# Two graph-attention layers: the weights' split by other engines and at other times, two heads' scores from sums W·a, and one comparison for two groups' destination rows

## The edit

The 16 pieces of the second layer's weights (network 0) and the 24 of network 1's first layer are split in the counting blocks, six in each of the first seven (four in the last of them): SP loads and stores, ACT makes the high half in one instruction instead of two, DVE makes the low half. The 32 pieces of network 1's second layer are split by ACT and DVE between the chunks of network 1's heads, SP loading and storing. POOL subtracts no more of these 72.

The scores of network 1 no longer come from its features: DVE sums W·a over each piece of 512 columns (48 sums, two or three pieces in each tile of network 0's second features) into eight columns `v1`, split into halves; TensorE multiplies x by them, 18 products of four columns for a tile and two heads, once between the tiles of the norm and once between the features of network 1's first head. One transposition serves two heads. The maxima of the first head stand between its features, and the first chunk of sums between its weights.

The destination one-hot rows of a step's two groups come from one comparison of two tensors, instead of two comparisons with a scalar each.

```diff
 # one-hot rows (DVE)
                     for k in range(GRP):
                         nc.vector.tensor_scalar(oh_src[:, slot * GRP + k, :], node_iota, edge_cols[...], None, ALU.is_equal)
-                        last = nc.vector.tensor_scalar(oh_dst[:, slot * GRP + k, :], node_iota[:, b * P:(b + 1) * P],
-                                                       edge_cols[:, bass.ds(g * GRP + k + 256, 1)], None,
-                                                       ALU.is_equal)
+                    last = nc.vector.tensor_tensor(
+                        oh_dst[:, bass.ds(slot * GRP, GRP), :],
+                        node_iota[:, b * P:(b + 1) * P].unsqueeze(1).to_broadcast([128, GRP, P]),
+                        edge_cols[:, bass.ds(g * GRP + 256, GRP)].unsqueeze(2).to_broadcast([128, GRP, P]), ALU.is_equal)
 # placing of the split
-        N_EARLY = 30
-        EARLY = [range(N_EARLY * t // T, N_EARLY * (t + 1) // T) for t in range(T)]
-        LATE = [range(N_EARLY + N_LATE * g // HA, N_EARLY + N_LATE * (g + 1) // HA) for g in range(HA)]
+        N_A = N_W2A + HB * KF
+        SLOTS_A = 6
+        BATCH = [range(min(N_A, SLOTS_A * b), min(N_A, SLOTS_A * (b + 1))) for b in range(T)]
+        V_SLOTS = 4
+        V_STEP = [range(24 * t // T, 24 * (t + 1) // T) for t in range(T)]
+        LATE = [range(N_A + 2 * i, N_A + 2 * i + 2) for i in range(KB)]
+        LATE_AT = [LATE[i + 2] if i + 2 < KB else range(0) for i in range(KB)]
 # ACT, high halves
             def split_jobs(jobs):
                 for m in jobs:
...
-                    high_piece(NW0 + m, wsp(m)[0:rows, 0, 0:w], stage[0:rows, m % 2, 0:w])
+                    view, halves, _, _ = job(m)
+                    halves_free(act, m)
+                    piece_in(act, m)
+                    nc.scalar.activation(halves[:, 0], view, ACT.Copy, scale=W_SCALE).then_inc(job_hi, 1)
 # DVE, low halves (POOL: gone), and the sums W·a
+            def split_jobs(jobs):
+                for m in jobs:
+                    view, halves, _, _ = job(m)
+                    dve.wait_ge(job_hi, m + 1)
+                    nc.vector.scalar_tensor_tensor(out=halves[:, 1], in0=view, scalar=W_SCALE, in1=halves[:, 0],
+                                                   op0=ALU.mult, op1=ALU.subtract).then_inc(job_lo, 1)
+            def weight_sums(js):
+                for j in js:
+                    k, i = j // KF, j // (2 * KF)
...
+                    for a in range(2):
+                        nc.vector.tensor_tensor_reduce(out=junk_v[:, a], in0=v_piece[:, j % V_SLOTS, :],
+                                                       in1=v_row[k % 2][:, a, :], scale=W_SCALE, scalar=0.0,
+                                                       op0=ALU.mult, op1=ALU.add,
+                                                       accum_out=v1_f[:, k, a, j % KF:j % KF + 1]).then_inc(v_sum, 1)
...
             for b in range(T):
                 one_hots(b, lo, hi)
                 x_low(b)
                 if b >= 1:
+                    split_jobs(BATCH[b - 1])
                     scores_0(b - 1)
 # PE, scores of two heads
+            def pair_scores(i, t, out):
+                terms = [(j, lx, lv) for j in range(KF) for lx, lv in ((0, 0), (0, 1), (1, 0))]
+                for j, lx, lv in terms:
+                    last = nc.tensor.matmul(out, xt[:, t % 2, lx, j, :], v1[:, j, lv, i, :],
+                                            start=(j, lx, lv) == terms[0], stop=(j, lx, lv) == terms[-1])
+                last.then_inc(al1_done, 1)
             def turn_y(d):
                 turn_x(T + d, ytile[0:P, d % 2, :], lambda: pe.wait_ge(y_done, d + 1))
+                if d >= 1:
+                    pair_scores(0, d - 1, PS[0:P, 7, 300:304])
 # PE, network 1
             for t in range(T):
                 head_features(0, t)
-            head_scores(0)
-            for t in range(3):
-                head_features(1, t)
-            turn_m(G1)
-            for t in range(3, T + 5):
+                if t == 0:
+                    pe.wait_ge(al1_used, T)
+                    turn_scores(G1, 2, 2)
+                pair_scores(1, t, PS[0:P, t % 2, 0:4])
+            head_features(1, 0)
+            turn_scores(G1 + 2, 2, 2)
+            turn_m(G1, 3)
+            for t in range(1, T + 5):
                 if t < T:
                     head_features(1, t)
                 if t >= 5:
                     chunk(0, -1, t - 5)
-            head_scores(1)
+                    chunk(0, 0, t - 5)
 # DVE, network 1
             def head_low(k, t):
                 nc.vector.scalar_tensor_tensor(out=hh[0:P, k % 2, 1, t, :], in0=acc, ...)
-                scores(n, G1 + k, t, junk_head, acc, arow1)
...
-            for t in range(T):
+            for t in range(3):
                 head_low(0, t)
-            for t in range(2):
-                head_low(1, t)
-            maxima(G1)
-            weights_of(G1, lambda t: head_low(1, t + 2) if t + 2 < T else None)
+            maxima(G1, between)      # between: the low halves of five more tiles, two splits
+            head_low(0, 8)
+            head_low(0, 9)
+            split_jobs(LATE[1])
+            head_low(1, 0)
+            weights_of(G1, lambda t: head_low(1, t + 1) if t + 1 < T else None)
```

More of the change, by code:

```diff
@@ L193, in gnn_kernel @@
         w_scaled = sem("w_scaled")
+        v_sum = sem("v_sum")
+        v1_ready = sem("v1_ready")
+        al1_done = sem("al1_done")
+        al1_used = sem("al1_used")
         w_hi = sem("w_hi")
         w_lo = sem("w_lo")
-        ws_stored = [sem(f"ws_stored{i}") for i in range(2)]
+        job_in = [sem(f"job_in{i}") for i in range(6)]
+        job_hi = sem("job_hi")
+        job_lo = sem("job_lo")
+        job_stored = [sem(f"job_stored{i}") for i in range(6)]
+        late_in = [sem(f"late_in{i}") for i in range(2)]
+        late_stored = [sem(f"late_stored{i}") for i in range(2)]
+        v_in = [sem(f"v_in{i}") for i in range(4)]
         w2_in = sem("w2_in")
@@ L201, in gnn_kernel @@
         arow_used = sem("arow_used")
+        v_row_in = [sem(f"v_row_in{i}") for i in range(2)]
         al_sum = sem("al_sum")
@@ new lines, in gnn_kernel @@
+        halves_a = [hl_out[:, i, 0:1024].rearrange("p (l n) -> p l n", l=2) for i in range(2)]
+        halves_a += [zb[:, :].bitcast(F16)[:, i * 1024:(i + 1) * 1024].rearrange("p (l n) -> p l n", l=2) for i in range(2)]
+        halves_a += [nomask[:, 8 + i, 0:1024].bitcast(F16).rearrange("p (l n) -> p l n", l=2) for i in range(2)]
+        halves_b = arow1[:, :, :].rearrange("p a n -> p (a n)").bitcast(F16).rearrange("p (s l n) -> p s l n", s=2, l=2)
+        v_piece = hreg[:, 0:V_SLOTS * 512].rearrange("p (s n) -> p s n", n=512)
@@ new lines, in gnn_kernel, with job, piece_in @@
+        v_row = [arow1, stage]
+        def job(m):
+            rows, w, ap, to = JOBS[m]
+            if m < N_A:
+                return stage_a[0:rows, m % SLOTS_A, 0:w], halves_a[m % SLOTS_A][0:rows, :, 0:w], ap, to
+            return stage[0:rows, m % 2, 0:w], halves_b[0:rows, m % 2, :, 0:w], ap, to
+        def piece_in(eng, m):
+            if m < N_A:
+                eng.wait_ge(job_in[m % SLOTS_A], 16 * (m // SLOTS_A + 1))
+            else:
+                eng.wait_ge(late_in[m % 2], 16 * ((m - N_A) // 2 + 1))
@@ L282, in gnn_kernel, with halves_free, jobs_stored @@
+        def halves_free(eng, m):
+            if m >= N_A + 2:
+                eng.wait_ge(late_stored[m % 2], 16 * ((m - N_A) // 2))
+            elif SLOTS_A <= m < N_A:
+                eng.wait_ge(job_stored[m % SLOTS_A], 16 * (m // SLOTS_A))
+        def jobs_stored(eng):
+            for i in range(SLOTS_A):
+                eng.wait_ge(job_stored[i], 16 * len(range(i, N_A, SLOTS_A)))
         LAG = 3
@@ L334, in load_piece @@
                     pool.wait_ge(w_lo, n - 1)
[L335 to L339, removed]
+                pool.dma_start(stage[:, n % 2, 0:FH], w1_0[n // 2 * 128:(n // 2 + 1) * 128, n % 2 * FH:(n % 2 + 1) * FH]).then_inc(w_in[n % 2], 16)
             def low_piece(n):
                 pool.wait_ge(w_hi, n + 1)
[L344 to L356, removed]
+                hi, lo = [w1a[:, n // 2, l, n % 2 * FH:(n % 2 + 1) * FH] for l in range(2)]
+                nc.gpsimd.tensor_tensor(lo, stage[:, n % 2, 0:FH], hi, ALU.subtract).then_inc(w_lo, 1)
+                if n + 2 < NW0:
                     load_piece(n + 2)
-            def split_io(jobs):
-                for m in jobs:
-                    low_piece(NW0 + m)
             def load_w1b(k):
@@ L517, in store_turned, with load_job, job_io, load_late @@
                 sp.dma_start(x1t[d], xt[:, d % 2].rearrange("p l k n -> p (l k n)")).then_inc(yt_stored[d % 2], 16)
+            def load_job(m):
+                if m >= SLOTS_A:
+                    sp.wait_ge(job_lo, m - SLOTS_A + 1)
+                view, _, ap, _ = job(m)
+                sp.dma_start(view, ap).then_inc(job_in[m % SLOTS_A], 16)
+            def job_io(jobs):
```

(136 more changed lines are left out.)

140 lines of the change are left out of this document (66 added, 74 removed).

## What the kernel has to compute

```python
def gat_layer(x, src, dst, W, a_src, a_dst, b, heads, d_out, concat):
    h = (x @ W).reshape(N, heads, d_out)
    as_n = jnp.einsum('nhd,hd->nh', h, a_src)
    ad_n = jnp.einsum('nhd,hd->nh', h, a_dst)
    e = leaky_relu(as_n[src] + ad_n[dst], 0.2)
    ex = jnp.exp(e - segment_max(e, dst)[dst])
    alpha = ex / (segment_sum(ex, dst)[dst] + 1e-16)
    out = segment_sum(alpha[:, :, None] * h[src], dst)
    return (out.reshape(N, -1) if concat else out.mean(axis=1)) + b

# network 0: 8 heads of 96, then 1 head of 768; network 1: 4 heads of 512, then 1 head of 768
# loops are added to the edges of network 1
x = layernorm(x + network0(x, src, dst))
x = layernorm(x + network1(x, src, dst))
```

## The kernel as it stood

| what | value |
|---|---|
| three runs | 1905.57, 1909.84, 1903.74 us; median 1905.57 us |
| the profiled execution, span | 1908.0 us |
| busy: PE, PEld | 1429.9 us (75%), 959.6 us (50%) |
| busy: DVE, ACT, POOL | 1262.3 us (66%), 610.0 us (32%), 267.2 us (14%) |
| counting and first features, about 28 to 252 us | PE 187.3, DVE 178.3, ACT 96.2, POOL 87.1 us busy |
| eight heads of the first layer, 252 to 690 us | PE 211.9, DVE 381.9, ACT 178.1, POOL 98.8 us busy |
| second layer of network 0: features, 690 to 798 us | PE 83.1, DVE 47.8 us busy |
| its sums and norm, 905 to 1002 us | PE 78.0, DVE 52.3 us busy |
| network 1 up to the end of its first weights, 1002 to 1168 us | PE 116.1, DVE 98.2, ACT 40.4 us busy |
| its four heads, 1168 to 1560 us | PE 353.5, DVE 264.9, ACT 152.1 us busy |
| its second layer, 1560 to 1908 us | PE 302.8, DVE 143.6 us busy |

### One profiled run, no edit

The page is one execution under the profiler, slowest core; times in us unless marked ns, Lnnn a source line. Parts: engine busy times, 40 slices in busy tenths (PEclk is TensorE's granted clock), DMA queues, the critical chain, the costliest instruction groups (busy, mean ns, idle before and its releaser), DMA issues.

```text
span 1908.0 us, 20513 instructions
## 1 busy us (share of the span) xinstructions
PE 1429.9 (75%) x7193; PEld 959.6 (50%) x7193; DVE 1262.3 (66%) x1864; ACT 610.0 (32%) x781; POOL 267.2 (14%) x382
## 2 busy tenths in 40 slices
PE   6898804544566556977879369989989696999597
PEld 3666602222333324866755235545545254888486
DVE  7788739999899864269554595685784921113784
ACT  3345513444345343015011142442442521000420
POOL 7133421223211230000001010010000000000000
PEclk9999957776777677988989788999999698999799
DMA  3123333223222133111443221423422348111032
GB/s 88 39 60 89 102 86 94 90 91 100 69 75 62 55 105 68 41 50 34 120 145 103 74 93 26 80 80 71 77 59 55 88 37 149 65 65 44 1 85 86
DMA packets 86283, 142.99 MB, mean 75 GB/s; under 512 B 62626, under 2 KB 62938, under 8 KB 83484
## 3 DMA queue, kind: packets, MB, share of 16 engines
q0 software_dynamic: 21040, 93.42, 17.0%
q1 hardware_dynamic: 65160, 48.45, 11.7%
HBM read 101.12 MB, written 40.72 MB: 74 GB/s over the span
## 4 chain that ended last, share of the span: by engine, by line
PE 48%; DVE 29%; issue 7%; DMA 6%; ACT 6%; DVEq 1%; POOL 1%; ACTq 0%; POOLq 0%
PE PS L596 12%; PE PS L778 10%; DVE ring L1253 9%; PE PS L851 8%; PE PS L599 6%; PE PS L696 6%; DVE ring L1300 4%; DVE ring L1315 4%; DVE areg L1315 3%; PE PS L637 2%; DMA h1s<-hl_out 2%; DVE hl_out L1388 2%; DVE areg L1322 2%; ACT areg L996 1%; PE PS L721 1%
## 5 line engine op out<-in xcount | busy, mean ns | idle before, releaser
L696 PE MATMUL PS<-areg,hreg 125*128 125x375 f32 (+1 forms) x480 | 213.8, 599 | 76.0 <-DVE areg L1315 76.0
L851 PE MATMUL PS<-areg,hreg 125*128 125x375 f16 (+1 forms) x1440 | 261.9, 342 | 2.7 <-DVE ring L1343 2.7
L988 ACT ACTIVATE ring<-ring,al_low 125x1250 f32<-125x1250 f32 x140 | 186.9, 1335 | 183.0 <-DVE ring L1300 181.8
L1300 DVE SCALAR_TENSOR_TENSOR ring<-p_b,al_rest 125x1250 f32<-125x1250 f32 x140 | 212.0, 1522 | 40.1 <-DMA p_b<-p_rows 23.5
L778 PE MATMUL PS<-hreg,areg 125*125 125x385 f16 (+1 forms) x1200 | 207.2, 334 | 23.6 <-DVE areg L1322 23.6
L851 PEld LDWEIGHTS PS<-areg,hreg 125*128 125x128 f16 x1440 | 141.0, 98 | 117.8 <-DVE ring L1343 3.1
L778 PEld LDWEIGHTS PS<-hreg,areg 125*125 125x125 f16 x1200 | 166.4, 139 | 62.6 <-issue 19.1
L696 PEld LDWEIGHTS PS<-areg,hreg 125*128 125x128 f32 x480 | 100.6, 219 | 170.5 <-issue 100.4
L1253 DVE CUSTOM_DVE_ANT_0 ring<-wbuf,nomask 125x1250 bf16<-125x1250 f32 x80 | 139.3, 1803 | 25.9 <-DMA wbuf<-as_rows 25.7
L596 PE MATMUL PS<-areg,ring 128*125 128x384 f16 (+1 forms) x680 | 145.5, 334 | 9.2 <-DMA ring<-h1s 8.0
L1402 DVE SCALAR_TENSOR_TENSOR hreg<-PS,hreg 125x768 f16<-125x768 f32 x20 | 19.2, 958 | 183.8 <-ACT hreg L1091 183.8
(11 more groups left out here) (186 smaller groups left out, 2256.9 us busy)
## 6 DMA issues: line engine op xcount, KB each, us to landing
xt<-x1t POOLq DMA_DIRECT2D x40, 375.0 KB, 3.3
p_b<-p_rows SPq DMA_DIRECT2D x12, 1220.7 KB
h1s<-hl_out SPq DMA_DIRECT2D x32, 312.5 KB, 8.9
ring<-h1s POOLq DMA_DIRECT2D x9, 1000.0 KB, 5.1
stage<-in_L_gnn_W POOLq DMA_DIRECT2D x44, 192.0 KB, 2.9
stage<-in_L_gnn_W POOLq DMA_DIRECT2D x24, 256.0 KB, 4.2
w2b_s<-xt POOLq DMA_DIRECT2D x32, 192.0 KB, 2.4
wbuf<-as_rows SPq DMA_DIRECT2D x8, 610.4 KB
```

The source lines that it names most:

```text
L696: last = nc.tensor.matmul(PS[:, bank + q, 0:w], h0[0:P, t, g, :], a32[0:P, t, c:c + w], start=t == 0, stop=t == T - 1)
L851: last = nc.tensor.matmul(PS[:, bank + q, 0:w], lhs, ahl[0:P, l, t, c:c + w], start=t == 0 and i == 0, stop=t == T - 1 and i == len(terms) ...
L988: nc.scalar.activation(ring[0:P, j % 2, :], ring[0:P, j % 2, :], ACT.Exp, bias=al_low[0:P, g % 2, t:t + 1]).then_inc(exp_done, 1)
L1300: nc.vector.scalar_tensor_tensor(out=ring[0:P, j % 2, :], in0=p_b[0:P, 0, :], scalar=al_rest[0:P, g % 2, t:t + 1], in1=p_b[0:P, 1, :], op0 ...
```

## A guess before measuring

DVE was taken to bound the first layer's eight heads, ACT's pieces to stand on the counting's chain, PE to bound later heads; -28 - 18 + 2 + 18 - 29 = -55 us gave 1850 us, 8 in 10 between 1815 and 1885.

## Measured

The kernel now needs 2.9% less time.

| | before | after |
|---|---|---|
| median | 1905.93 us (four runs, 1903.74 to 1909.84) | 1854.02 us (four runs, 1848.15 to 1856.27) |
| ratio to before | 1 | 0.9709, 95% interval 0.968 to 0.9739 |
| profiled execution, span | 1908.0 us | 1846.3 us |
| busy PE, DVE, ACT, POOL | 1429.9, 1262.3, 610.0, 267.2 us | 1433.6, 1227.8, 569.4, 87.6 us |

The change makes the kernel 51.9 us faster by the medians. On a second chip, where the kernel before took 1909.05 us, the kernel after took 1864.89 us (ratio 0.9767, 0.9736 to 0.9797; last experiment), so the gain is 44 to 52 us by the medians, 44 to 55 us by the ratios.

The account below looks back on a forecast made before the run.

Parts of the forecast that it names:

- The long maxima come from POOL; without it 28 us come off the heads: First layer's eight heads: POOL's subtractions stretch DVE's maxima from 1450 to 1803 ns; taking POOL out saves 28 us.
- 18 us back in the counting: Counting: ACT's pieces with their two slots stand on the chain, also behind the last block; moving them gives 18 us.
- The merged comparison and the missing POOL give back what the low halves cost: Counting, on DVE: 40 low halves cost 22 us; the merged comparison and POOL's absence give about as much back.
- The sums W·a cost 2 us, the scores between the tiles of the norm 18 us: Network 0's second features and norm: 48 sums beside a busy PE cost 2 us; score products, PE-limited, lose 18 us.
- 29 us in network 1, and 0 in its later heads: Network 1: hidden DVE work, maxima, sums and first chunk outweigh score products, net 29 us gained; later heads, PE-bound, 0.

Follow-up runs that it names:

- last experiment: The kernel after, unchanged, on the second chip beside the same kernel with two comparisons: 1864.89 us, ratio 0.9767 to the kernel before.

## Review

### Why the prediction was right in sum, and where its terms were not

The main cause of the 51.9 us is that POOL no longer subtracts beside DVE in the eight heads of the first layer. With those 42 subtractions alone left out of the kernel before, it fell from 1914.27 to 1872.25 us (ratio 0.9815, 0.9768 to 0.9863: 35 us by the ratio, 42 by the medians, where the whole change gives 44 on that chip); with 40 put back into the kernel after, it rose from 1864.89 to 1901.65 us. The 1850 us that were forecast lie 4 us below the measured 1854.02, and the range 1815 to 1885 holds it. The mechanism of the largest term was right; that the sum came out so near is luck, since most terms were off, in both directions, and one was missing.

- "The long maxima come from POOL; without it 28 us come off the heads": the mechanism was right, the size too small. The heads became 43.4 us shorter. The maxima's busy time fell by 28.2 us (139.3 to 111.1), which is the forecast; the term left out DVE's idle time, which fell by 15.5 us in the heads, from 45.6 to 30.1. Without POOL's subtractions alone 36.4 us were gone. ACT's part, pieces in front of the exponentials that DVE waits for, was not in the sum; without ACT's instructions too the heads were 4.7 us shorter still, one profile each.
- "18 us back in the counting": 9.2 us were measured up to the copy of the scores, 251.95 to 242.79 us. With the transfer of the rows and the maxima of the first two heads, three of whose instructions POOL had stretched, the first weights come 15.1 us earlier. DVE did not become a limit: it takes the 40 low halves and is still busy for 3.3 us less before the first weights, 225.9 instead of 229.2. No run tried this term alone.
- "The merged comparison and the missing POOL give back what the low halves cost": only the missing POOL does. The group went from 62.6 us (176 of 356 ns) to 36.1 us (88 of 410 ns), and that looks like 26 us; but the mean of 356 ns held the instructions that POOL had stretched to as much as 2.02 us, and with two comparisons put back into the kernel after, without POOL beside them, the group took 50.6 us. Of the instructions before, the median was 248 ns, so two cost 0.50 us and the one that replaces them 0.41. In undisturbed steps the next step begins after 1.23 us before and 1.24 us now, since neighbours on DVE overlap. With two comparisons put back the kernel took 1864.81 us, with one 1864.89 us.
- "The sums W·a cost 2 us, the scores between the tiles of the norm 18 us": the two stages together became 13.6 us longer. Up to the first sums of the second layer it is 6.7 us (133.7 to 140.4 us), where 2 were forecast: behind the features TensorE waited 11.8 us for DVE, which makes the sums there, instead of 3.7. Behind them it is 6.9 us, where 18 were forecast. A tile's 18 products had been priced at 2.1 us from ten one-column fp32 products at 0.118 us. They do take 1.82 to 2.08 us in four tiles, at a granted clock of 0.50; in the other six, at 1.00, they take 0.99 us, 55 ns each. The ten come to 13.5 us instead of 21, and those of the last three tiles hardly lengthen the stage: from the last of its sums to network 1's first features it is 18.4 us, and was 17.8.
- "29 us in network 1, and 0 in its later heads": up to the last product of its heads 23.6 us came, from 590.8 to 567.2 us, and 7.9 us went back behind them. What was missing is the way in which the 32 pieces of the last layer come back as waits. The last of them is stored at 1517 us and the loads of that layer's weights wait for it; the store of the heads' rows, which ran beside these loads, took 21.5 instead of 15.6 us, and TensorE stood for 23.0 instead of 15.1 us until the rows were loaded back. ACT waits for the pieces' loads inside the ELUs, 74.2 us in all, much of it hidden behind TensorE, which is busy for 439.0 of the 492.0 us from the first weights to the last product, and was for 441.4 of 503.4. What these waits cost together was not tried on the chip; the 7.9 us, and the loads as their cause, are read from the profiles.

So the -55 us, set against the -61.7 us of the two profiles, were a sum of errors that mostly cancel: 15 too little in the heads, 3 too much before them, 6 too much loss in the middle, and 13 too much gain in network 1.

The Trainium skill (SBUF — State Buffer, section "Who interferes with whom") says that a DVE instruction with two inputs in SBUF contends with a GpSimd instruction that reads SBUF, and that the pair of ports which the two share is an exclusive lock. The trace agrees: a subtraction of POOL that began inside one of the maxima lasted 1.71 instead of 1.16 us, and the next of the maxima 2.40 instead of 1.45 us.

### What to carry to other kernels

A mean over a group of equal instructions that lies well above its minimum is worth a look at the order of time: here 1803 ns against 1450 was a second engine's work, and moving that work off that engine gave some 36 us. Work that is put between other work for an engine with time to spare must also end early enough: the last of the moved pieces stood in front of the next layer's loads, these ran beside a store that the layer waits for as well, and 8 us went back. A chain of waits that ends in "issue" has not named what was waited for; here it was the load issued last before TensorE went on. And a group's time falls for more than one reason; a comparison that had lost 26 us in its row was worth nothing when undone alone.

### What was not expected of the hardware

A small product on TensorE is cheap: with 128 x 125 fp16 weights and four columns, 18 of them, each with its own weights, followed each other at 55 ns, where ten fp32 products of one column took 118 ns each, both at a granted clock of 1.00; at 0.50 the 18 took 101 to 116 ns each. And the hold between POOL and DVE does not shrink with the size of DVE's instruction: a sum over 125 x 10 values took 994 ns instead of some 180 behind one of the added subtractions, 0.8 us more, and the maxima over 1250 values lost 0.95 us.
